# A graph network with two mixture-of-experts layers on one core: empty message rounds in spans of four, an earlier load of hot rows, and row stores of five blocks

### What is the reference?

```python
x = x + gnn0(layernorm(x))        # segment_sum(w * (x @ W)[src], dst) + bias
x = x + moe0(layernorm(x))        # 8 experts, top 2
x = x + gnn1(layernorm(x))        # h = x @ W_in + b_in, then 3 layers:
    #   pooled = segment_sum(w * h[src], dst) + h
    #   hid = relu(bn(pooled @ W1 + b1));  h = relu(bn(hid @ W2 + b2))
x = x + moe1(layernorm(x))        # shared expert + 8 private experts, top 2
```

### What was edited?

Three parts. A helper walks the empty rounds in spans of four and is used by GpSimd in the first aggregation and by all four engines in the three layers (TensorE and VectorE in their second loop only). The hot rows of the first network are loaded by SyncE in the block of the first aggregation. Row stores take five blocks a transfer, out of two halves of SBUF with five places each.

```diff
+    def rounds_in_spans(self, eng, n, first, ahead, body):
+        with eng.Fori(0, -(-(COLD_ROUNDS + ahead - first) // SPAN)) as o:
+            with eng.If(n > o * SPAN + (first - ahead)):
+                with eng.Fori(0, SPAN) as s:
+                    body(o * SPAN + s + first)
...
# stage_aggregate_nodes
+    hot_ctx = ExitStack()
+    Hh = pg.sb("hot_rows", [P, HOT, D], ctx=hot_ctx)
+    s_ld = pg.sem("share_rows")
...
         with pg.block() as block:
+            @block.sync
+            def _(sp):
+                load_hot_rows(pg, sp, Hh, s_ld)
...
-                with pool.Fori(0, COLD_ROUNDS) as i:
-                    agg.gather_round(pool, n, i)
+                agg.rounds_in_spans(pool, n, 0, 0, lambda i: agg.gather_round(pool, n, i))
...
-    with ExitStack() as ctx:
-        Hh = pg.sb("hot_rows", [P, HOT, D], ctx=ctx)
-        s_ld, s_mm, s_add = (pg.sem(f"share_{n}", ctx) for n in ("rows", "mm", "add"))
+    with hot_ctx as ctx:
+        s_mm, s_add = (pg.sem(f"share_{n}", ctx) for n in ("mm", "add"))
         with pg.block() as block:
-            @block.sync
-            def _(sp):
-                load_hot_rows(pg, sp, Hh, s_ld)
...
# stage_aggregate_features
-                with act.Fori(0, COLD_ROUNDS + 1) as i:
-                    agg.stage_round(act, n, i)
+                agg.rounds_in_spans(act, n, 0, 1, lambda i: agg.stage_round(act, n, i))
...
-                with pool.Fori(0, COLD_ROUNDS) as i:
-                    agg.gather_round(pool, n, i)
+                agg.rounds_in_spans(pool, n, 0, 0, lambda i: agg.gather_round(pool, n, i))
...
-                with pe.Fori(0, COLD_ROUNDS - PIECES) as i:
-                    agg.product_round(pe, n, i + PIECES)
+                agg.rounds_in_spans(pe, n, PIECES, 0, lambda i: agg.product_round(pe, n, i))
...
-                with dve.Fori(0, COLD_ROUNDS - PIECES) as i:
-                    agg.add_round(dve, n, i + PIECES)
+                agg.rounds_in_spans(dve, n, PIECES, 0, lambda i: agg.add_round(dve, n, i))
...
# Dense
-        self.rows = sb("rows2", [P, ROWS, D])
+        self.rows = sb("rows2", [P, 2, U, D])
...
     def rows_out(self, dve):
         for j in range(NT):
             dve.wait_ge(self.s_tr, j + 1)
-            if j >= ROWS:
-                dve.wait_ge(self.s_st[j % ROWS], 16 * (j // ROWS))
-            self.pg.nc.vector.tensor_copy(self.rows[:, j % ROWS, :], self.pg.ps[0:P, j % BANKS, 0:D]
+            q = j // U
+            if j % U == 0 and q >= 2:
+                dve.wait_ge(self.s_st[q % 2], 16 * (q // 2))
+            self.pg.nc.vector.tensor_copy(self.rows[:, q % 2, j % U, :], self.pg.ps[0:P, j % BANKS, 0:D]
                                           ).then_inc(self.s_row, 1)
...
     def rows_store(self, sp):
-        for j in range(NT):
-            sp.wait_ge(self.s_row, j + 1)
-            sp.dma_start(self.pg.H[j * P:(j + 1) * P, :], self.rows[:, j % ROWS, :]).then_inc(self.s_st[j % ROWS], 16)
+        for q in range(NT // U):
+            sp.wait_ge(self.s_row, U * (q + 1))
+            sp.dma_start(self.pg.H[q * U * P:(q + 1) * U * P, :].rearrange("(j p) d -> p j d", p=P),
+                         self.rows[:, q % 2, :, :]).then_inc(self.s_st[q % 2], 16)
```

### What did one profiled run look like?

The page is one execution under the profiler, slowest core; times in us unless marked ns, Lnnn a source line. Parts: engine busy times, 40 slices in busy tenths (PEclk is TensorE's granted clock), DMA queues, the critical chain, the costliest instruction groups (busy, mean ns, idle before and its releaser), DMA issues. The chain is left out here.

```text
span 3087.9 us, 53132 instructions
## 1 busy us (share of the span) xinstructions
PE 2372.4 (77%) x14132; PEld 2132.5 (69%) x14132; DVE 1368.5 (44%) x3807; ACT 921.0 (30%) x2699; POOL 1481.8 (48%) x1446
## 2 busy tenths in 40 slices
PE   1989959999768707877656776467776599999999
PEld 0789959888667604766535766356665399999988
DVE  6689986656353243344333443334443631110122
ACT  4258868878012201000030000120000323333332
POOL 1388867777004371777714777327776001111152
PEclk9889979999859957898768888689887689999999
DMA  2100013333028832333313333223333149999932
GB/s 77 37 4 3 3 41 101 104 105 101 8 70 293 273 84 72 105 104 105 104 18 109 105 104 105 55 73 105 104 105 97 29 134 309 325 329 326 326 88 64
DMA packets 250555, 363.13 MB, mean 118 GB/s; under 512 B 64306, under 2 KB 195855, under 8 KB 250055
## 3 DMA queue, kind: packets, MB, share of 16 engines
q0 software_dynamic: 73728, 163.66, 19.7%
q1 hardware_dynamic: 173460, 194.84, 19.4%
q10 hardware_dynamic: 3250, 3.20, 0.3%
HBM read 322.19 MB, written 38.64 MB: 117 GB/s over the span
## 5 line engine op out<-in xcount | busy, mean ns | idle before, releaser
L802 POOL DMA_INDIRECT z_or_xn<-h_rows,agg_idx x768 | 729.5, 950 | 338.8 <-issue 225.1
L833 PE MATMUL ps<-z_or_xn 128*128 128x125 f32 x3072 | 483.6, 322 | 276.1 <-DMA z_or_xn<-h_rows,agg_idx 239.5
L833 PEld LDWEIGHTS ps<-z_or_xn 128*128 128x128 f32 x3072 | 450.3, 232 | 314.1 <-issue 237.1
L1415 POOL DMA_INDIRECT moe_room<-h_rows,moe_inverse x112 | 105.8, 945 | 712.5 <-PE ps L1496 393.0
L860 DVE TENSOR_TENSOR h_features<-h_features,ps 128x250 f32 x384 | 159.1, 414 | 507.2 <-PE ps L833 460.8
L783 ACT CAST agg_idx<-slots 128x4 int32 x264 | 51.8, 196 | 1063.3 <-PE ps L833 589.2
L635 POOL DMA_INDIRECT payloads<-pay_st,idx_st x176 | 247.3, 1405 | 160.0 <-DMA idx_st<-slot_i 106.6
L802 POOL DMA_INDIRECT agg_room<-h_rows,agg_idx x256 | 249.1, 973 | 97.4 <-issue 70.2
L1615 ACT ACTIVATE moe_room<-ps,moe_b 128x128 f32<-128x128 f32 x560 | 162.6, 367 | 367.8 <-PE ps L1508 367.8
L841 DVE TENSOR_SCALAR z_or_xn<-col,agg_key 128x125 f32<-128x125 f32 x792 | 241.1, 368 | 32.0 <-ACT agg_key L784 31.8
L503 PE MATMUL ps<-perm_tile,perm_weighted 125*128 125x296 f32 x1792 | 247.4, 301 | 9.7 <-ACT perm_weighted L490 9.7
(11 more groups left out here) (272 smaller groups left out, 3711.1 us busy)
## 6 DMA issues: line engine op xcount, KB each, us to landing
moe_w_ring<-in_L_ffn_W1p_dram SPq DMA_DIRECT2D x38, 1024.0 KB, 6.4
moe_w_ring<-in_L_ffn_W2p_dram SPq DMA_DIRECT2D x38, 1024.0 KB, 7.0
moe_w_ring<-in_L_ffn_w_dram SPq DMA_DIRECT2D x76, 256.0 KB, 5.0
moe_room<-in_L_ffn_W1p_dram SPq DMA_DIRECT2D x18, 1024.0 KB, 6.3
moe_room<-in_L_ffn_W2p_dram SPq DMA_DIRECT2D x18, 1024.0 KB, 7.0
expert_out<-moe_room SPq DMA_DIRECT2D x112, 128.0 KB, 6.3
z_or_xn<-h_rows,agg_idx POOLq DMA_INDIRECT x768, 2.7
moe_room<-in_L_ffn_w_dram SPq DMA_DIRECT2D x36, 256.0 KB, 4.9
```

The costliest lines, as they stand in the source:

```text
L802: self.pg.nc.gpsimd.indirect_dma_start(self.G[:, k, :], None, self.pg.H, bass.IndirectOffsetOnAxis(ap=self.idx[:, k:k + 1], axis=0)).then_ ...
L833: last = nc.tensor.matmul(out[:, c, :], self.G[:, k, c * 128:(c + 1) * 128], self.S[:, k, :], start=(u == 0), stop=(u == PAIR - 1))
```

### How fast was the old version?

| | us |
|---|---|
| median of 3 runs | 3091.38 (3087.35 to 3095.3) |
| profiled execution, its own time | 3089.73 |
| its span | 3087.9 |
| PE busy | 2372.4 (77%) |
| POOL busy | 1481.8 (48%) |
| DVE busy | 1368.5 (44%) |
| ACT busy | 921.0 (30%) |

### What was predicted before the run?

GpSimd's gathers pace the message loops; VectorE's empty rounds end layer aggregations and transfers end store phases. -15.7 + 0.6 - 6.4 + 5.9 = -15.6 us, giving a median of 3075.8, span 3066 to 3085.

### What happened to the run time?

Faster: a run takes 0.54% less time than it did.

| | us |
|---|---|
| kernel before, median of 4 runs | 3091.66 (3087.35 to 3095.3) |
| changed kernel, median of 4 runs | 3073.97 (3069.2 to 3075.56) |
| ratio, 95% interval | 0.9946 (0.9933 to 0.9958) |
| profiled execution of the changed kernel | 3069.2, its span 3067.4 |

By the medians the change makes the kernel 17.7 us faster; the ratio, which is not the quotient of these two medians, gives 0.54% (interval 0.42% to 0.67%), 16.7 us. The forecast was 15.6.

The account below looks back on a forecast made before the run.

Parts of the forecast that it names:

- Empty rounds: Tails of three layers' aggregations: 12 empty rounds on VectorE become 3 empty spans of 0.78 us, saving 15.7 us.
- the starts: Layer starts, where the first key comes from ScalarE: one more loop head of 0.2 us, three times, costing 0.6 us.
- GpSimd's spans in the first aggregation: First aggregation: GpSimd's walk costs or gains nothing, since VectorE's spans end that block.
- VectorE stayed last: Layer aggregation's end: VectorE still finishes last at 1563.0, with TensorE's walk at 1559.2 and GpSimd's drain at 1558.0.
- Hot rows: Block behind the first aggregation: TensorE no longer waits for the load, saving 6.4 us (bounds 5.9 and 6.6).
- The load's cover: First aggregation: TensorE's 13.6 us wait for clearing `A_hot` hides the load; cost nothing, or 4 us without it.
- Stores: Three row-store phases: rate stays, first store waits for the fifth copy, costing 5.9 us together (8.9 at the other end).
- the fixed part: Row stores: time beyond a transfer's bytes, taken as 1.48 us from the last store; the hot-row load gave 2.48.
- 3: GpSimd pays for spans: 16 span heads in four aggregations each show 0.5 us, 8 us go back, 3084; chance 0.08.
- 4: Aggregation tails: another engine ends the block nearly with VectorE, so half of the 15.7 us goes, 3084; chance 0.05.
- 1: Row stores: long fixed part makes the two halves starve the transfers, 31 us in three phases, 3107; chance 0.04.
- Rival 2: Row stores: five-block transfers reach 326 GB/s, three phases give -15.3 in place of +5.9, 3055; chance 0.04.

Follow-up runs that it names:

- e2: Only the earlier load of the hot rows, in the first aggregation's block, added to the kernel before: 3078.43 us, ratio 0.9971.
- e3: Only the five-block row stores added to the kernel before: 3098.44 us, ratio 1.0037.
- e1: The changed kernel with the load and the stores taken back, leaving only the spans: 3069.96 us, ratio 0.9946 against the kernel before.
- e4: The changed kernel without its store part, so spans and early load only: 3066.28 us, ratio 0.9929 against the kernel before.
- e5: Spans and early load, with one-block row stores each sent as two transfers of 112 and 13 partitions: 3042.96 us, ratio 0.9858 against the kernel before.
- e6: The changed kernel with one half of five places instead of two for the row stores: 3113.64 us, ratio 1.0082 against the kernel before.
- e8: The changed kernel with each five-block store sent as two transfers of 112 and 13 partitions: 3049.84 us, ratio 0.9876 against the kernel before.

### Why was the prediction right, by its steps?

**Empty rounds: right, near 1 us too small.** The prediction had -15.7 and +0.6 for the starts, together -15.1. Over all profiles, the aggregations without spans (before, e2, e3) average 1021.3 us and those with the helper (the change, e1, e4, e5, e6, e8) 1005.1: -16.2. The term was taken from spans of 0.78 us in the first aggregation; these took 0.73, and the step out of the full span (1553.4 to 1553.5) 0.1 instead of 0.2. GpSimd's spans in the first aggregation cost nothing, as said: 362.4 us in e1_spans against 363.0. VectorE stayed last, as said, though TensorE was nearer behind than worked out: 2.7 us ahead of it and not 3.8.

**ScalarE's start: right.** At the first layer's aggregation its first copy starts 1.3 us after the end of the block before (1221.1 to 1222.41); before it was 1.1 (1227.8 to 1228.90), so +0.2 as forecast. The gathers' longer wait for keys (8.5 us in all) is for the most part another matter: it is 113.7 us in e1_spans and 122.3 in e3_stores, so it comes with the stores. It contains GpSimd's wait ahead of each layer's first gather, which reaches back over the stores, and these end later.

**Hot rows: right, 0.4 us too small.** Seven profiles with the early load have a share block of 46.8 us on average, three without 53.6: -6.8 against -6.4. I allowed 0.3 us from the start of the block to TensorE's first product; it was 0.1. The load's cover held: the first aggregation is 361.7 to 363.2 us with it and 362.4 to 363.0 without.

**Stores: right mechanism, 0.7 us too small.** The phases end 28.3 us each behind the fifth copy, where the sum had 28.1. From the three phases of before (25.8, 26.2, 26.4) that is +6.5 against +5.9, and the store blocks of the profiles say +6.6: 232.35 us on average in the change and e3, 225.7 in before, e1, e2 and e4. The mis-sized piece is mainly the fixed part, 1.48 us from the kernel's last store: it measured 1.8 in a turn of e6_onehalf. That last store carries 125 KB; the other end I kept, 2.48 from the load, was further off.

**The sum.** -16.2 - 6.8 + 6.6 = -16.4 us, and the medians gave -17.7 with an interval of -20.7 to -13.0. The steps missed by -1.1, -0.4 and +0.7 us, which cancel in part; none of them was right by luck. The remaining 1.3 us are within the interval. Blocks that the change doesn't touch differ as much between profiles: the first mixture took 300.5 to 304.4 us over the ten kernels, the preparation 432.4 to 437.5, with no relation to the parts that a kernel has. For the same reason a median can stand up to 3 us from the sum of its three columns (e3: +10.4 against 1.5 - 0.3 + 6.2 = +7.4). What sets those stretches was not tried.

**The rivals.** All four fell: e1 showed the whole gain (3 and 4), e3 the size (1) and the sign (2). Rival 2 had a rule of the Trainium skill behind it, "DMA: Bandwidth & Descriptors", section "Rules for kernel authors": coalesce small transfers into one large one, as under 64 KB one pays mostly overhead. These stores carry 125 KB, and here coalescing five blocks cost 6.2 us in the store blocks (10.4 by the medians), as the rate stayed at 121 GB/s and the first byte left four copies later. The fit that the prediction quotes with it, from the Trainium skill's page "DMA: Bandwidth & Descriptors" (section "Anatomy of one DMA"), is given there for transfers that GpSimd issues, which the prediction leaves out; these leave SyncE, and one took some 7.1 us to land (VectorE's wait of 7.09 in e6_onehalf), where that fit says 3.5.

What the prediction lacked was a question to the earlier trace rows: a DMA share of 0.34 with nothing else moving was taken as the rate of these transfers, and the way to a faster one lay in their shape. It had no part in the sum, but it was worth as much as the whole change: 18.0 us in the store blocks and 23.5 by the medians, against 17.7.

### What carries over to other kernels?

When a phase ends with its transfers, look at the DMA share in its windows: a steady share far below 1 while nothing else moves can mean, as here, that each transfer is spread thin, and then the number of partitions (or the slowest dimension) is worth changing ahead of the size. Coalescing stores that were bound by their rate only delayed the first byte by the copies that it waited for. Loops sized for the largest input cost their empty rounds on whichever engine reaches its end last. One test over all the rest removed most of what spans had left; it does so here because the four full rounds of the second loop just fill its first span.

### What did the hardware show that was not expected?

A transfer of 125 partitions held a DMA share of 0.34 and about 120 GB/s at 125 KB and at 625 KB. The same 625 KB as 112 and 13 partitions moved at 0.80 and 237 GB/s with no copy beside them, and at 0.54 and 159 GB/s block by block, at the pace of the copies.

An empty span is dear for what it executes. On VectorE its listed instructions (a register step of 40 ns, branches of 56 and 63 ns, and one more register operation of 63) are 222 ns of the period of 0.73 us; the other 0.5 us belong to no instruction in the profile. The Trainium skill's page "Advanced Engine Details and Errata" (section "Control Flow Timing") gives about 51 ns for a plain branch and 108 for a compare-and-branch; an estimate by that page, two compare-and-branches, would be 0.22 us a span, and the trace has over three times that.
